# Graph attention with residual and layer norm: low u made by VectorE, and one more key block split by GpSimd

### What is the reference?

```python
def edge_scores(h, a_k):
    e = einsum('bid,bjd->bij', h * a_k[:, 0], h)
    return leaky_relu(e, negative_slope=0.2)
scores = where(adj == 1, edge_scores(h, a_0), -9e15)   # 2, 3, 4 select a_1, a_2, a_3
alpha = softmax(scores, axis=-1)
out = layernorm(x + einsum('bij,bjd->bid', alpha, h))  # h = x
```

### What was edited?

VectorE makes low u in one step, (aux * a_0) - high u, where ScalarE wrote the whole u to SBUF and GpSimd subtracted. `LATE` goes from 2 to 1, so that key block 1 becomes a split block like 2 and 3, and GpSimd splits seven blocks of x and not six. `MIX_ORDER` puts block 4 second and block 1 sixth.

```diff
-    LATE = G // 2
-    MIX_ORDER = (0, 1, 4, 5, 6, 7, 2, 3)
+    LATE = 1
+    MIX_ORDER = (0, 4, 5, 6, 7, 1, 2, 3)
...
-            def split_low_u(n, half):                                   # GpSimd
-                cols = slice(half * HALF, (half + 1) * HALF)
-                pool.wait_ge(u_ready, 2 * n + half - 1)
-                if half and n > 1:
-                    pool.wait_ge(masked_ready, TB * n - 1)
-                nc.gpsimd.tensor_tensor(u_lo[:, n % 2, cols], u_sb[:], u_hi[:, n % 2, cols].bitcast(F32),
-                                        ALU.subtract).then_inc(u_lo_ready, 1)
...
             def step(s):                                                # GpSimd
-                for n, half in x_turned_in(s - 2):
-                    if s != G + 3:
-                        split_low_u(n, half)
...
-                if s == G + 2:
-                    split_low_u(1, 1)
...
                 for n, half in x_turned_in(BACK + G * g - 2):           # TensorE, back(g)
-                    pe.wait_ge(u_ready, 2 * n + half - 1)
+                    pe.wait_ge(u_lo_ready, 2 * n + half + 1)
...
-            def whole_u(n, half):                                       # ScalarE
-                act.wait_ge(u_lo_ready, 2 * n + half)
-                nc.scalar.mul(u_sb[:], aux[:], a_sb[:, 0:1]).then_inc(u_ready, 1)
...
                     high_u(n, half)
-                    whole_u(n, half)
...
+            def low_u(n, half):                                         # VectorE
+                cols = slice(half * HALF, (half + 1) * HALF)
+                dve.wait_ge(u_hi_ready, 2 * n + half + 1)
+                nc.vector.scalar_tensor_tensor(out=u_lo[:, n % 2, cols], in0=aux[:], scalar=a_sb[:, 0:1],
+                                               in1=u_hi[:, n % 2, cols].bitcast(F32),
+                                               op0=ALU.mult, op1=ALU.subtract).then_inc(u_lo_ready, 1)
...
                     low_h(n, half)                                      # VectorE, step(s)
+                for n, half in x_turned_in(s - 1):
+                    low_u(n, half)
                 if 0 <= s - TURN < T - 2:
                     split_low_probs(s - TURN)
```

More of the change, by code:

```diff
@@ L103, in gat_residual_norm @@
         u_lo = sb("u_lo", [P, 2, N], F32R)
-        u_sb = sb("u_sb", [P, HALF])
         x_sb = sb("x_sb", [P, XS, TB, D])
@@ L151, in gat_residual_norm @@
         h_lo_ready = sem("h_lo_ready")
-        u_ready = sem("u_ready")
         u_lo_ready = sem("u_lo_ready")
```

### What did one profiled run look like?

How to read it: one execution, slowest core, us unless ns; L and a number is a source line. 1 busy time by engine, 2 the same in 40 slices (tenths; PEclk the granted TensorE clock), 3 DMA queues, 4 the chain that set the end, 5 groups by cost and what they waited for, 6 DMA issues and landing times.

```text
span 261.6 us, 5058 instructions
## 1 busy us (share of the span) xinstructions
PE 252.4 (96%) x1596; PEld 211.9 (81%) x1596; DVE 226.5 (87%) x605; ACT 213.0 (81%) x388; POOL 199.7 (76%) x249
## 2 busy tenths in 40 slices
PE   7998999999999999999999999999999999999990
PEld 7887787878878887888878887887878788787890
DVE  1989878998989899899989889899989989998473
ACT  4599989797998969887997979898898979787620
POOL 5563957559688996979999796879779796949851
PEclk9999999999999999999999999999999999999996
DMA  6989989997799999999899999999998889940112
GB/s 164 329 159 118 277 145 187 109 277 85 131 168 237 160 195 138 147 204 164 174 168 209 158 187 144 168 214 164 194 159 174 107 150 200 99 76 1 44 40 81
DMA packets 30155, 41.23 MB, mean 158 GB/s; under 512 B 1968, under 2 KB 18352, under 8 KB 30128
## 3 DMA queue, kind: packets, MB, share of 16 engines
q0 software_dynamic: 8160, 15.73, 56.1%
q1 hardware_dynamic: 21824, 25.17, 27.8%
q10 hardware_dynamic: 144, 0.00, 0.0%
HBM read 37.75 MB, written 4.19 MB: 160 GB/s over the span
## 4 chain that ended last, share of the span: by engine, by line
PE 92%; DVE 4%; ACT 1%; issue 1%; POOL 1%; DVEq 0%; POOLq 0%
PE turned L587 20%; PE S L558 18%; PE mix L614 10%; PE S L566 9%; PE mix L622 8%; PE mix L620 8%; PE mix L621 8%; PE aux L664 3%; PE mix L506 2%; PE aux L519 2%; PE S L650 1%; DVE masked L899 1%; DVE leaky L873 1%; PE S L614 1%; DVE probsT_lo L958 1%
## 5 line engine op out<-in xcount | busy, mean ns | idle before, releaser
L587 PE MATMUL turned<-ident,probs 128*128 128x128 f32 x512 | 76.6, 273 | 1.0 <-DVE probsT_lo L958 0.6
L587 PEld LDWEIGHTS turned<-ident,probs 128*128 128x128 f32 x512 | 61.5, 140 | 17.8 <-issue 8.5
L781 ACT ACTIVATE probs<-masked,negmax 128x1024 f32<-128x1024 f32 x64 | 73.3, 1146 | 0.1
L773 ACT ACTIVATE leaky<-S 128x896 f32<-128x896 f32 (+7 forms) x63 | 40.8, 647 | 21.0 <-PE S L566 14.7
L958 DVE TENSOR_TENSOR probsT_lo<-turned,probsT_hi 128x512 fp32r<-128x512 f32 x62 | 42.6, 687 | 12.0 <-ACT probsT_hi L792 12.0
L899 DVE CUSTOM_DVE_ANT_0 masked<-leaky,edges,oldmin 128x896 f32<-128x896 f32 (+6 forms) x56 | 50.5, 901 | 1.3
L873 DVE SCALAR_TENSOR_TENSOR leaky<-S,leaky 128x896 f32<-128x896 f32 (+7 forms) x63 | 45.9, 729 | 6.1 <-ACT leaky L773 6.0
L792 ACT CAST probsT_hi<-turned 128x512 fp32r<-128x512 f32 x62 | 37.3, 602 | 10.0 <-PE turned L587 9.6
L396 POOL TENSOR_TENSOR late_lo<-probsT,late_hi 128x512 fp32r<-128x512 f32 x30 | 39.0, 1301 | 2.5
L394 POOL TENSOR_SCALAR late_hi<-probsT 128x512 fp32r<-128x512 f32 x30 | 28.8, 959 | 14.1 <-ACT probsT L792 14.1
L887 DVE CUSTOM_DVE_ANT_0 masked<-S,edges 128x128 f32<-128x128 f32 (+6 forms) x56 | 38.1, 681 | 0.0
(11 more groups left out here) (101 smaller groups left out, 479.7 us busy)
## 6 DMA issues: line engine op xcount, KB each, us to landing
edges<-in_adj_dram POOLq DMA_DIRECT2D x30, 512.0 KB, 7.5
edges<-no_edges SPq DMA_DIRECT2D x28, 512.0 KB, 4.4
out_dram<-normed SPq DMA_DIRECT2D x15, 256.0 KB, 3.7
x_sb<-in_x_dram SPq DMA_DIRECT2D x7, 512.0 KB, 6.2
adj_sb<-in_adj_dram SPq DMA_DIRECT2D x2, 512.0 KB, 7.4
adj_sb<-in_adj_dram SPq DMA_DIRECT2D x1, 1024.0 KB, 9.6
x_sb<-in_x_dram SPq DMA_DIRECT2D x2, 256.0 KB, 3.5
out_dram<-normed SPq DMA_DIRECT2D x2, 128.0 KB, 1.8
```

The lines of the kernel that those rows point to most:

```text
L587: mm = nc.tensor.transpose(turned[:, half, k * P:(k + 1) * P], probs[:, t % 2, j * P:(j + 1) * P], ident[:])
L773: nc.scalar.mul(leaky_cols(J, J * P, N), S[:, t % 2, J * P:N], 1.0 / BIG).then_inc(copied, 1)
L781: nc.scalar.activation(probs[:, t % 2], masked[:, t % 2], ACT.Exp, bias=negmax[:, c:c + 1], scale=-1.0, accum_out=rowsum[:, c:c + 1]).then ...
```

### What were the times without the change?

| | before |
|---|---|
| time, median of 3 runs | 263.86 us (263.22 to 263.91) |
| profiled execution: time, span | 263.4 us, 261.6 us |
| TensorE matmul (PE) busy | 252.4 us, 96% |
| VectorE (DVE) busy | 226.5 us, 87% |
| ScalarE (ACT) busy | 213.0 us, 81% |
| GpSimd (POOL) busy | 199.7 us, 76% |
| granted TensorE clock, mean | 0.992 |

### What happened to the run time?

New time over old: 1.057, so slower.

The changed kernel takes 278.80 us (278.31 to 279.14), against 263.77 us for the kernel before in the same comparison: 1.057 times the time, with a 95% interval of 1.0556 to 1.0583. The forecast was 265.3 us in a range of 262.2 to 267.8 us. The direction was right, but of the rise of 15.0 us only 1.4 us were forecast.

The account below looks back on a forecast made before the run. The prediction took TensorE, busy 96% of the span, as the bound: 263.86 - 2.4 + 4.3 = 265.8 us, put at 265.3 us because the first batch's stall may partly replace existing waits; range 262.2 to 267.8 us.

Parts of the forecast that it names:

- The direction: Whole kernel: slower by over 0.3% at chance 0.52, within 0.3% at 0.21, faster by over 0.3% at 0.27.
- I count nothing for either: VectorE's low u, about 0.69 us in an equal idle gap, and GpSimd's added split, with deadlines steps away: no cost.
- Key block 4, moved to second place in a group's mix, waits for x_lo: TensorE stalls at block 4: 1.2 us in the first batch, 0.4 to 0.5 in seven later; 4.3 us lost.
- A split block for a plain one saves 0.16 us: TensorE's mix in 15 groups: a split block takes 0.70 us, a plain one 0.86; 2.4 us saved in all.
- TensorE bounds the kernel: Whole span: TensorE is busy for 96%, so only its own work or waits added there change the time.

### Why was the prediction wrong?

The main cause is the wait of TensorE for low u. Twice in a batch of eight tiles, in the step after VectorE makes low u, TensorE turns the finished mix back into `aux`, the PSUM bank from which u is read. Before, ScalarE's whole copy of u released that bank: in the trace it ended at 134.82 us, and TensorE started to write at 135.48 us. Now VectorE's low u is the last reader, and VectorE has it behind the masking of the tile's scores: it ended at 143.36 us, when TensorE had been done with the scores ahead of the turn since 142.87 us. Twelve such stalls, some 0.75 us each, made up 9.0 of the 14.7 us by which TensorE's steps grew in all (a step runs from one tile's first score matmul to the next tile's). With low u alone changed, the kernel took 273.97 us; with nothing but TensorE's turn moved 1.1 us later in its order in that same kernel, 265.11 us, against 263.86 us for the kernel before. VectorE kept its 10.4 us of low u in that run, so it is the wait that costs, and not the work.

- **"I count nothing for either", of VectorE's low u and GpSimd's third split: this step failed, for low u.** The prediction asked whether VectorE has time for low u, and it had: low u took 0.74 us where 0.69 us was forecast, and the idle time there was used up. It did not ask who waits for the end of low u. The diff shows it: the wait ahead of the turn back goes from `u_ready`, which ScalarE raised, to `u_lo_ready`, which VectorE raises. The whole copy looked like spare work, and it was what freed the bank early. A term put at nothing was the largest of the sum: 9.0 us.
- **Key block 4, moved to second place in a group's mix, waits for x_lo, which GpSimd makes: right in kind, and in size where it was read.** The wait was forecast for the even groups, in the seventh step of a batch, at 4.3 us in all. In the batch whose rows were read the stall was 0.25 us, against 0.3 us forecast; in the first batch 1.5 us, against 1.4 us worked out and 1.2 us put into the sum. In the last batch it was 1.55 us, where 0.4 to 0.5 us had been assumed. The seventh steps grew by 3.8 us in all; the forecast's 4.3 us less the gain of 0.16 us in eight groups makes 3.0 us. So the wait that the forecast had is a quarter of the rise, and its right direction owes more to the wait that it put at nothing.
- **Block 4 in odd groups, in the third step of a batch, was left out.** It waits there for probsT_lo, the low part of the probabilities, which VectorE makes: 0.48 us in the fifth batch. In the trace before, probsT_lo ended at 132.68 us, with block 4 due at 132.83 us in its new place, too thin a margin to count on. And it did not stay: VectorE's mask of 896 columns in the step ahead, which took 1.15 us in every batch before, took 1.45 to 1.57 us in six of the eight, beside GpSimd's first split of the probabilities, and probsT_lo stands behind it. The third steps grew by 1.7 us in all.
- **A split block for a plain one saves 0.16 us: right, and worth nothing in any run.** With GpSimd's x_lo made one tile sooner, the third steps had no wait and took 3.70 us, against 3.86 us before. But TensorE reaches its next wait sooner by as much. Even with block 4 and the turn back both asked for later, TensorE's 63 steps took 231.4 us, against 231.6 us before: what the split gave was spent waiting for ScalarE's copy of the turned probabilities, 0.25 us in the fourth step of a batch and 0.10 us in the eighth.
- **That TensorE bounds the kernel was true of the kernel before only.** There it came to the turn back 0.66 us after ScalarE's copy, and to block 4 3.3 us after x_lo (150.80 and 147.47 us). The change turned both margins negative, and VectorE went from 4% to 31% of the chain that ended last.

The split and the new order cost less in the whole change than on their own: with low u left to ScalarE and GpSimd, the kernel took 275.62 us, as x_lo comes up to 2.3 us late there, and TensorE's granted clock fell to 0.5 for 3.4 us behind the longest wait. In the whole change, with TensorE's turn back 1.1 us later and so low u's wait taken away, the kernel still took 272.69 us, 9 us above before; with block 4 asked for a step later as well, and the turn back 1.9 us later, 265.73 us. So these two calls of TensorE are 13.1 of the 15.0 us. Moving only block 4 made it 282.22 us, as TensorE then stood 17.2 us ahead of the turns back, where it had stood 6.6 us. The last 1.3 to 2 us above the kernel before were not followed.

### What carries over to other kernels?

When an engine gives up a copy out of a PSUM bank, look up who reads that bank last afterwards, where that read stands in its engine's order, and when the next writer wants the bank; the margin there is to be compared with the length of the new last read and of what stands ahead of it. Waits on one engine lie in series: taking away the earlier one shows its worth only once the later one is gone, and parts of a change measured one at a time need not add up. A test that moves only the place at which the bound engine asks, and leaves all work as it is, tells a wait from a load.

The Trainium skill's page "PSUM — Partial Sum Buffer", section "PSUM bank collisions raise a hardware error", gives the rule that accesses to PSUM are guarded by semaphores by bank and quadrant, and not by address. By that rule the turn back has to wait for low u, which reads the same bank; no run here tried it without the wait.

### What did the runs show of the hardware?

VectorE's mask, which reads two tensors in SBUF, took very different times with the same shape. With x_lo (GpSimd subtracts the high part of x from x) made a tile sooner, a mask of 384 columns took 2.18 us instead of 0.62 us: x_lo had begun 0.35 us ahead of it and took 2.11 us, and the mask ended 0.42 us after it. GpSimd is held in the same way. In the timeline of the changed kernel:

```profile
141.47 1.22 DVE L876 CUSTOM_DVE_ANT_0 masked<-leaky,edges,oldmin 128x768 f32<-128x768 f32 x1
...
141.96 1.86 POOL L384 TENSOR_TENSOR late_lo<-probsT,late_hi 128x512 fp32r<-128x512 f32 x1
...
144.50 1.29 POOL L384 TENSOR_TENSOR late_lo<-probsT,late_hi 128x512 fp32r<-128x512 f32 x1
...
156.51 1.28 POOL L384 TENSOR_TENSOR late_lo<-probsT,late_hi 128x512 fp32r<-128x512 f32 x1
...
156.62 1.45 DVE L876 CUSTOM_DVE_ANT_0 masked<-leaky,edges,oldmin 128x256 f32<-128x256 f32 x1
```

The subtraction that began inside a mask, at 141.96 us, took 1.86 us for what takes 1.29 us elsewhere, and ended 1.13 us after the mask. The mask that began 0.11 us behind a subtraction, at 156.62 us, ended 0.28 us after it, at 158.07 us; that shape took 0.48 us in the first and the last batch of the kernel before. So in each pair the one that came second got at most 0.2 us of its work done while the first ran, and the subtraction that came first took no longer than usual (1.28 us): nearly all of the time the second stood. The Trainium skill's page "SBUF — State Buffer", section "SBUF: two separate sides", says so: the port pair that VectorE and GpSimd share is an exclusive lock for the whole instruction, also between a VectorE operation with two SBUF inputs and a GpSimd one that reads SBUF. This trace agrees, with the numbers above.

The mask at 156.62 us stands right ahead of low u (158.00 us) in the step before the eighth place's turn back, where TensorE then stood for 0.46 us. So GpSimd's split, which TensorE needs only steps later, still moved TensorE's wait. The kernel before had that mask held as well, at 1.18 us in six batches, and nothing waited, as ScalarE's copy freed the bank. With x_lo made a tile sooner, the mask took 0.48 us in the second batch, and the step with the turn back took 3.81 us, against 3.78 us before and 4.45 us in the changed kernel. In a batch's fourth step the hold is not the reason: the longest stall, 0.80 us at 207.84 us, came behind a mask that took its plain 1.02 us.
